# Weights of a gated block turned by DMA instead of TensorE, with a new order of the beginning

### What is the reference?

```python
# x: 4 x 1024 x 1024 f32; weight, W_q: 1024 x 1024; router: 64 x 1024; ctx: 4 x 64 x 1024
def _per_block_dequant(w):            # blocks of 128 x 128
    amax = clip(max(abs(block)), 1e-4)
    q = (w * (448 / amax)).astype(float8_e4m3fn).astype(float32)
    return q * (amax / 448)
# attention: q = LN(x) W_q^T + b_q; scores = q . router / 32, masked by itok;
# softmax over the best two of 64 sets; sum of their rows of ctx
x = x + tanh(g_xattn) * attention(layernorm(x), ctx, itok, router, W_q, b_q)
# layer: per token and block of 128 quantised in the same way
out = matmul(per_token_dequant(layernorm(x)), _per_block_dequant(weight).T).astype(bfloat16)
x = x + tanh(g_ffn) * out
```

### What was edited?

A weight group is now rounded as the tiles are: ScalarE takes a magnitude (`w_abs`), VectorE adds its maximum with a constant and takes it off again; the bf16 result goes through a DMA transpose into the place of the low part in `wt`. ScalarE writes the high part from it with the block scale, one 128 x 128 piece at a time, VectorE the low part in place. GpSimd has no weight work left and issues the loads of groups 4 to 7. The eight turns of weights on TensorE and their PSUM banks are gone; the maxima alternate between two banks. The order of all engines ahead of the loop is new, with tiles 0 and 1 of the layer product and slots 2 and 3 written out in it; six tiles are turned and scored ahead of the loop.

```diff
-            eng.tensor_tensor(qb[:, w % R2, :], w_rows[:, w, :], ec[:, w % R2, :],
-                              ALU.subtract).then_inc(w_q_done, 1)
+        def turned_q(w):
+            return wt[:, 1, :, w * P:(w + 1) * P].bitcast(BF16)
...
+            def turn_weight(w):
+                sp.wait_ge(w_q_done, w + 1)
+                sp.sem_inc(w_turn_allowed, 1)
+                sp.dma_start_transpose(turned_q(w), qb[:, w % R2, :]).then_inc(w_turned[w % R2], 16)
...
+            turn_weight(0)
+            turn_weight(1)
+            load_x(first(1))
+            load_x(first(2))
+            load_x(first(3))
+            turn_weight(2)
...
-            def w_add_magic(w):
-                pool.wait_ge(w_c_done, w + 1)
-                pool.tensor_tensor(w_rows[:, w, :], w_rows[:, w, :], ec[:, w % R2, :],
-                                   ALU.add).then_inc(w_t_done, 1)
+            def load_late():
+                for w in range(HB, OB):
+                    pool.dma_start(w_rows[:, w, :], weight[w * P:(w + 1) * P, :]).then_inc(ld_w[w], 16)
...
-            def w_dequantise(w):
+            def w_magnitude(w):
+                act.wait_ge(w_v_done, w + 1)
+                if w >= R2:
+                    act.wait_ge(w_q_done, w - R2 + 1)
+                act.activation(w_abs[:, w % R2, :], w_rows[:, w, :], ACT.Abs, scale=MAG_MUL).then_inc(w_a_done, 1)
+
+            def w_high(w):
                 act.wait_ge(wdown_done, w // HB + 1)
+                act.wait_ge(w_turned[w % R2], 16 * (w // R2 + 1))
+                q = turned_q(w)
                 for f in range(KB):
+                    ins = act.activation(wt[:, 0, f, w * P:(w + 1) * P], q[:, f, :], ACT.Copy,
                                          scale=w_down[:, w * KB + f:w * KB + f + 1])
+                ins.then_inc(w_hi_done, 1)
...
-            def w_magic(w):
-                dve.tensor_scalar(ec[:, w % R2, :].bitcast(U16), upper(w_rows[:, w, :]), UPPER_EXPONENT_BITS, None,
-                                  ALU.bitwise_and).then_inc(w_e_done, 1)
-                dve.tensor_scalar(ec[:, w % R2, :], ec[:, w % R2, :], ROUND_MUL, ROUND_MIN,
-                                  ALU.mult, ALU.max).then_inc(w_c_done, 1)
+            def w_add_magnitude(w):
+                dve.wait_ge(w_a_done, w + 1)
+                dve.scalar_tensor_tensor(out=w_rows[:, w, :], in0=w_abs[:, w % R2, :], scalar=MAG_MIN,
+                                         in1=w_rows[:, w, :], op0=ALU.max, op1=ALU.add).then_inc(w_t_done, 1)
+            def w_rounded(w):
+                dve.wait_ge(w_t_done, w + 1)
                 if w >= R2:
+                    dve.wait_ge(w_turned[w % R2], 16 * (w // R2))
+                dve.scalar_tensor_tensor(out=qb[:, w % R2, :], in0=w_abs[:, w % R2, :], scalar=MAG_MIN,
+                                         in1=w_rows[:, w, :], op0=ALU.max, op1=ALU.subtract).then_inc(w_q_done, 1)
             def w_low(w):
-                for h in range(NH):
-                    dve.tensor_tensor(wt[:, 1, ks, cols], w_banks[w % 2][h], wt[:, 0, ks, cols],
-                                      ALU.subtract).then_inc(w_lo_done, 1)
+                dve.wait_ge(w_hi_done, w + 1)
+                for f in range(KB):
+                    ins = dve.scalar_tensor_tensor(out=wt[:, 1, f, cols], in0=q[:, f, :],
+                                                   scalar=w_down[:, w * KB + f:w * KB + f + 1], in1=wt[:, 0, f, cols],
+                                                   op0=ALU.mult, op1=ALU.subtract)
...
-            turn_x(first(0))
-            turn_maxima(2)
-            w_turn(0)
...
+            scores(first(5))
+            layer(first(0), 1, 4, 20)
+            layer(first(0), 0, 20, STEPS)
+            layer(first(0), 1, 20, STEPS)
+            layer(first(1), 0, 0, 8)
+            layer(first(1), 1, 0, 12)
...
```

More of the change, by code:

```diff
@@ L173, in flamingo_block @@
         psF = [psum(f"psF{h}", [P, HALF], F32) for h in range(NH)]
-        psV = [psum(f"psV{h}", [P, HALF], F32) for h in range(NH)]
+        psV = [psum(f"psV{h}", [P, HALF], F32) for h in range(2)]
         psX = [psum(f"psX{h}", [P, KH, P], F32) for h in range(NH)]
-        psFk = [bank[:].rearrange("p (k c) -> p k c", k=KH) for bank in psF]
-        psVk = [bank[:].rearrange("p (k c) -> p k c", k=KH) for bank in psV]
-        w_banks = [psFk, psVk]
         psS = psum("psS", [P, HALF], F32)
@@ L220, in flamingo_block @@
         w_v_done = sem("w_v_done")
-        w_e_done = sem("w_e_done")
-        w_c_done = sem("w_c_done")
+        w_a_done = sem("w_a_done")
         w_t_done = sem("w_t_done")
         w_q_done = sem("w_q_done")
-        w_xd_done = [sem(f"w_xd_done{odd}") for odd in range(2)]
-        w_ct_ready = sem("w_ct_ready")
+        w_turn_allowed = sem("w_turn_allowed")
+        w_turned = [sem(f"w_turned{odd}") for odd in range(2)]
         w_hi_done = sem("w_hi_done")
@@ L358, in load_x, with load_wq @@
                 sp.dma_start(xs[:, t.place, :], x[t.place, bass.ds(row_of(t), P), :]).then_inc(x_loaded[t.place], 16)
-            for w in range(HB):
-                load_w(w)
-            for c in range(WQ_CHUNKS):
+            def load_wq(c):
                 ks = slice(c * KB // WQ_CHUNKS, (c + 1) * KB // WQ_CHUNKS)
                 sp.dma_start(wq_rows[:, ks, :], w_q.rearrange("(k p) d -> p k d", p=P)[:, ks, :]).then_inc(ld_wq[c], 16)
-            for w in range(HB, OB):
-                load_w(w)
             load_x(first(0))
-            load_x(first(1))
-            for m in range(2, R4):
-                load_x(first(m))
+            load_w(0)
+            load_w(1)
+            load_w(2)
+            load_wq(0)
+            load_w(3)
+            load_wq(1)
+            load_wq(2)
+            load_wq(3)
             def reload(t):
@@ L396, in slot @@
                 elif live(-3):
[L397 to L400, removed]
+                    store(k.plus(-3))
                 if live(-1):
-                    turn_rows(k.plus(-1))
+                    turn_high(k.plus(-1))
+                if live(-1):
+                    turn_low(k.plus(-1))
+            turn_weight(0)
[4 more added lines that the diff above has]
+            turn_weight(2)
+            turn_weight(3)
+            turn_weight(4)
+            turn_weight(5)
             reload(first(0))
-            turn_rows(first(0))
+            turn_weight(6)
             reload(first(1))
+            turn_weight(7)
+            turn_high(first(0))
+            turn_low(first(0))
+            turn_high(first(1))
+            turn_low(first(1))
+            reload(first(2))
+            reload(first(3))
+            store(first(0))
+            turn_high(first(2))
+            turn_low(first(2))
             slots(sp, slot)
@@ L502, in _ @@
             mask()
[L503 to L510, removed]
+            load_late()
             rstd_x(first(0))
-            w_rounded(3)
-            w_dequantise(2)
+            rstd_x(first(1))
+            rstd_x(first(2))
             gather(first(0))
[L515 to L521, removed]
-            rstd_x1(first(0))
[L523 to L527, removed]
+            gather(first(1))
+            rstd_x1(first(0))
+            gather(first(2))
             dequantise(first(0))
@@ L530, in _ @@
             rstd_x1(first(1))
-            gather(first(2))
+            gather(first(3))
+            rstd_x1(first(2))
+            dequantise(first(1))
+            rstd_x(first(4))
+            gather(first(4))
+            dequantise(first(2))
+            rstd_x1(first(3))
+            rstd_x(first(5))
             def slot(k, live):
@@ L679, in _ @@
             act.dma_start(g_raw[:, 1:2], g_ffn.rearrange("(a n) -> a n", a=1)).then_inc(ld_gates, 16)
+            x_cols(first(0))
             router_cols()
             w_scale_up(0)
+            bias_cols_and_gates()
+            w_magnitude(0)
             w_scale_up(1)
-            bias_cols_and_gates()
+            w_magnitude(1)
             w_scale_up(2)
             w_scale_up(3)
+            w_magnitude(2)
+            w_high(0)
+            w_high(1)
             fold_less_mean()
-            w_dequantise(1)
@@ L689, in _ @@
[L689 to L692, removed]
+            w_magnitude(3)
             x_cols(first(1))
             w_scale_up(4)
+            fold_cols()
+            w_high(2)
+            scores_rows(first(0))
+            w_magnitude(4)
+            w_scale_up(5)
+            w_scale_up(6)
             exp_second(first(0))
-            w_scale_up(5)
+            w_magnitude(5)
+            w_magnitude(6)
+            x_cols(first(2))
@@ L697, in _ @@
             scores_rows(first(1))
-            w_scale_up(6)
-            w_dequantise(3)
-            w_high(1)
+            w_scale_up(7)
+            scores_rows(first(2))
+            w_high(3)
             centre(first(0))
-            w_high(2)
+            exp_second(first(1))
+            w_magnitude(7)
             squares(first(0))
```

(212 more changed lines are left out.)

106 lines of the change are left out of this document (31 added, 75 removed).

### Where does the old version spend its time?

One profiled execution on the slowest core, in us unless ns is written; L12 is line 12 of the kernel. 1 busy time (PEld: TensorE's weight loads), 2 busy tenths in 40 slices (PEclk: granted clock), 3 DMA queues, 4 the chain that ended last, 5 costly groups with the idle time before them and its releaser, 6 DMA issues.

```text
span 499.0 us, 8381 instructions
## 1 busy us (share of the span) xinstructions
PE 439.8 (88%) x2516; PEld 235.9 (47%) x2516; DVE 432.0 (87%) x809; ACT 339.4 (68%) x727; POOL 233.8 (47%) x199
## 2 busy tenths in 40 slices
PE   1856136598999999999999999999999999999996
PEld 1345125244555555555555555555555555554442
DVE  4799999579998989999999999989999999998641
ACT  1748495557777777777777777777777777776721
POOL 6596774044444444444444444444444444444110
PEclk9969556598999999999999999999999999999999
DMA  8941220738778787777777777777777777665432
GB/s 288 409 167 47 81 85 1 210 96 222 212 215 209 210 203 215 213 210 210 210 210 210 210 210 210 210 202 215 214 210 207 211 211 208 171 162 167 112 91 84
DMA packets 89558, 92.79 MB, mean 186 GB/s; under 512 B 70908, under 2 KB 70916, under 8 KB 89540
## 3 DMA queue, kind: packets, MB, share of 16 engines
q1 hardware_dynamic: 79184, 58.73, 43.8%
q0 software_dynamic: 9216, 33.56, 21.5%
q10 hardware_dynamic: 1140, 0.28, 0.3%
HBM read 59.00 MB, written 16.78 MB: 152 GB/s over the span
## 4 chain that ended last, share of the span: by engine, by line
PE 69%; DVE 13%; issue 8%; DMA 4%; ACT 3%; POOL 2%; DVEq 1%; POOLq 0%; SPq 0%; ACTq 0%
PE psF L884 56%; PE psS L859 5%; PE psX L760 5%; DVE late L1087 2%; DMA w_rows<-in_L_ffn_weight 2%; DMA out_x<-late 1%; DVE ec L1003 1%; DMA late<-w_rows 1%; DVE w_amax L965 1%; DVE ec L1006 1%; POOL xve L487 1%; PE psT L867 1%; DVE late L1145 1%; DVE wt L1017 1%; PE psF L819 1%
## 5 line engine op out<-in xcount | busy, mean ns | idle before, releaser
L884 PE MATMUL psF<-wt,late 128*128 128x512 f16 x1536 | 350.4, 383 | 7.5 <-DMA late<-w_rows 7.3
L884 PEld LDWEIGHTS psF<-wt,late 128*128 128x128 f16 x1536 | 149.0, 99 | 178.1 <-issue 10.3
L472 POOL DMA_INDIRECT picked<-in_ctx,idx x64 | 89.2, 1394 | 172.8 <-issue 134.5
L647 ACT ACTIVATE ob<-psF,pow 128x512 bf16<-128x512 f32 x64 | 43.9, 685 | 59.1 <-PE psF L884 59.1
L487 POOL TENSOR_TENSOR xve<-qb,down 128x1024 f32<-128x1024 bf16 x32 | 60.6, 1893 | 45.7 <-DVE qb L1131 45.7
L552 ACT ACTIVATE xve<-xve,up 128x128 f32<-128x128 f32 x256 | 78.0, 390 | 0.8 <-DVE up L1114 0.7
L639 ACT ACTIVATE w_rows<-xve 128x1024 f16<-128x1024 f32 x32 | 33.8, 1057 | 49.1 <-POOL xve L487 49.1
L1087 DVE SCALAR_TENSOR_TENSOR late<-picked,prob,xs 128x1024 f32<-128x1024 f32 x32 | 46.1, 1439 | 5.4 <-DMA out_x<-late 5.2
L1145 DVE SCALAR_TENSOR_TENSOR late<-ob,gates,late 128x1024 f32<-128x1024 bf16 x31 | 40.0, 1291 | 2.8 <-ACT ob L647 2.8
L606 ACT ACTIVATE xve<-late,sum 128x1024 f32<-128x1024 f32 x32 | 36.9, 1154 | 7.8 <-DVE late L1087 7.8
L582 ACT ACTIVATE xt<-psX 128x512 f32<-128x512 f32 x64 | 34.7, 593 | 10.5 <-PE psX L760 10.5
(11 more groups left out here) (92 smaller groups left out, 397.0 us busy)
## 6 DMA issues: line engine op xcount, KB each, us to landing
xs<-in_x SPq DMA_DIRECT2D x32, 512.0 KB, 3.4
out_x<-late SPq DMA_DIRECT2D x31, 512.0 KB, 4.7
w_rows<-in_L_ffn_weight SPq DMA_DIRECT2D x8, 512.0 KB, 11.9
late<-in_L_xattn_W_q SPq DMA_DIRECT2D x4, 1024.0 KB, 13.1
picked<-in_ctx,idx POOLq DMA_INDIRECT x64, 5.2
late<-w_rows SPq DMA_TRANSPOSE x64, 3.0
out_x<-late SPq DMA_DIRECT2D x2, 256.0 KB, 2.0
r_rows<-in_L_xattn_desc_router ACTq DMA_DIRECT2D x1, 256.0 KB, 7.2
```

The costliest lines, as they stand in the source:

```text
L472: pool.indirect_dma_start(picked[:, r, j, :], None, ctx_sets.rearrange("b n d -> (b n) d"), bass.IndirectOffsetOnAxis(idx8[:, r, j:j + 1], 0),
L647: act.activation(ob[:, r, h * HALF:(h + 1) * HALF], psF[h][:], ACT.Copy, scale=pow2[:, h:h + 1]).then_inc(ob_done, 1)
L884: mm = pe.matmul(psF[h][:], part[:, r, k, :], wt[:, w, k, h * HALF:(h + 1) * HALF], start=(i == 0), stop=(i == STEPS - 1))
```

### What were the times without the change?

| what | value |
|---|---|
| profiled execution, own time / span | 500.84 us / 499.0 us |
| TensorE matmul busy | 439.8 us (88%) |
| VectorE busy | 432.0 us (87%) |
| ScalarE busy | 339.4 us (68%) |
| GpSimd busy | 233.8 us (47%) |
| layer matmuls (L884), 1536 | 350.4 us |
| turning x (L760 psX), 256 | 35.1 us |
| scores (L859), 512 | 35.5 us |
| mean granted clock of TensorE | 0.942 |

### What did the forecast say?

TensorE bounds the loop, VectorE and ScalarE the beginning up to the second tile's product. That product starting 6 us earlier and 3 us for two tiles take 9 us off 501.9, giving 493 us, range 483 to 503.

### Did it help?

Change in run time: -2.7%.

The changed kernel takes 487.37 us (median of four runs, 486.22 to 487.90) against 501.07 us before in the same comparison; the ratio is 0.9726, 95% interval 0.9698 to 0.9755. That is 13.7 us faster. The profiled execution took 486.22 us, its span is 484.4 us (before: 500.84 and 499.0).

A forecast was written before the change was run, and what follows sets the result against it.

The forecast's parts named there:

- What bounds the kernel: Loop: TensorE busy without a gap, body unchanged; the change acts only before the second tile's layer product starts, at 113.7 us before.
- VectorE's stretches: Beginning: VectorE instructions lengthened while GpSimd works on weights, first additions 2979 against 1209 ns; some 5 us come back.
- What VectorE gains in work: Beginning: eight additions and seven more roundings at 1.2 us, about 18 us; VectorE about even or a few us ahead.
- The low parts: Beginning, VectorE: weights' low parts written in 64 pieces instead of 16, an estimated 3 us more.
- ScalarE as a second bound: Ahead of the first tile's high part: ScalarE gains about 12 us, to roughly 70 us; both engines bound the beginning.
- The way from the first tile's low part to the second product: About 15 us of VectorE work plus 3 us of turning; second product starts near 107 us, 6 us earlier.
- Two tiles turned and scored ahead: Ahead of the loop: two more tiles turned and scored while TensorE would wait, about 1.6 us each, 3 us.
- The way to the other side: Weight hand-over through transfers queued behind bulk loads starts the loop some 5 us later, 507 us; chance of slower 0.12.

### Why the forecast of 493 us was right in direction and too cautious by 5.6 us

The kernel went from 501.07 to 487.37 us; the forecast was 493 us in a range of 483 to 503 us. The main cause of the measured gain is the new order of the beginning, put on weights that GpSimd no longer works on: the new weight preparation in the old order took 499.18 us, only 1.5 us less than before, and the order then gave 11.8 us. Both are needed: the kernel after with 19 idle multiplications on GpSimd, in the same new order, took 510.67 us, more than before. What the new preparation does is make room: it silences GpSimd, which frees VectorE, and spends most of that on VectorE again.

- **What bounds the kernel.** The forecast said that the loop is full on TensorE and that everything is decided before TensorE stops waiting, read as the start of the second tile's layer product. This held: from that start to the end of the span it is 385.1 to 385.6 us in the kernel before and in three variants of the new one, and 383.2 us in the kernel after.
- **VectorE's stretches, the term that was mis-sized.** The forecast gave back "some 5 us" for instructions of VectorE that are lengthened while GpSimd works, which is the excess of the three first additions of a set alone. The trace before has 22 us of it: a 1.28 us addition took 6.39 us, a 0.29 us instruction on 128 x 2 elements 5.04 us, each until GpSimd's run was over. 6.7 of the 22 us sat in the two passes that went anyway and that the forecast counted with them; the other 15.6 us are what should have stood in place of the 5. With GpSimd's weight work cut to 64 columns in the kernel before it took 484.19 us, 16.5 us less; with 19 idle multiplications put on GpSimd in the kernel after it took 510.67 us, 23.3 us more. The Trainium skill, SBUF — State Buffer, section "Who interferes with whom", says that a VectorE instruction with two inputs in SBUF contends with a GpSimd instruction that reads SBUF, that VectorE's two-port modes contend with GpSimd too, and that whoever issues first holds the shared ports for the whole instruction while the other blocks fully. The trace agrees on the blocking (the addition from 52.78 us took 6.39 us), and it was held there over three GpSimd operations, not one; reductions in such stretches kept their 1.21 us.
- **What VectorE gains in work.** Eight additions and seven more roundings at 1.2 us were forecast as 18 us: measured 9.6 + 9.6 less the one old rounding of 1.2, 18.0 us. The low parts were put at 3 us more and cost 7.2 us (64 pieces, eight of them in 2.18 us, make 17.4 us against 10.2 us), another mis-sized term, of the other sign. In sum VectorE loses 31.3 us (15.7 of passes, 15.6 of other stretches) and gains 25.2 us, 6.1 us ahead; the forecast had it about even. The low part of the first tile came at 83.05 us instead of 89.41 us, 6.4 us earlier, where 87 us was forecast.
- **ScalarE as a second bound.** The forecast gave it 12 us more work, some 70 us ahead of the first tile's high part, and had both engines bind. Measured are 9.2 us more (19.3 of pieces and 8.4 of magnitudes, less 8.8 of evictions and 9.7 of dequantisation) and 58.9 us of work ahead of that high part, which came at 77.04 us instead of 88.06 us, 6 us ahead of VectorE's low part. So at that point VectorE bound, and not both.
- **What the forecast left out.** It counted work and not the waits between engines. In the old order the new weights made VectorE wait 4.7 us for ScalarE's magnitudes and 3.6 us for its high parts, more than those 6 us: the low part of the first tile came at 92.28 us, 2.9 us later than before. The new order took both waits away. The opening was worth 5.0 us, the interleaving in the middle 3.3 us.
- **The way from the first tile's low part to the second product** was forecast as 15 us of VectorE and 3 us of turning. VectorE's part is right: 83.05 to 98.09 us, 15.0 us. The second product followed 3.1 us later, at 101.2 us, but there the sum was met partly by luck: TensorE was busy with the first tile's product and did not wait for the second tile. The forecast's own sum, 87 + 15 + 3, gives 105 us and not the 107 us that it went on with. The second product starts 12.5 us earlier, not 6: 6.4 us because the first low part comes earlier, and 6.1 us because the way behind it took 18.2 us instead of 24.3 us. GpSimd's stretches are not the reason for those 24.3 us, as with GpSimd's weight work cut the same way took 24.5 us. VectorE idled 8.9 us in it before, 6.9 us of these for a sum of scores that TensorE did behind half of the first tile's product, and 0.6 us after.
- **Two tiles turned and scored ahead**, forecast at 1.6 us each, 3 us: the step was wrong, though 2.1 us less were measured from the second product to the end. Turning and scoring took 35.1 + 35.5 us for 32 tiles before, 2.2 us a tile. But six tiles were already turned and five scored ahead of the second product, so only one scoring of 1.03 us left the full stretch. The rest is a wait: 1.2 us for ScalarE in the kernel with the new order but the old slots. Writing out the slots gave 3.5 us in all.
- **The way to the other side**, hand-over of each weight through a transfer two buffers deep, 507 us: in the kernel after VectorE waited 1.2 us and ScalarE 1.5 us for turned weights, with a median of 4.0 us (at most 8.3) from issue to landing. The transfers did not bind. The hand-over between VectorE and ScalarE did, but only with the old order, and there it cost about what the method saved.

So the 493 us are a sum of terms that were off both ways: too little gain for the stretches and for the way to the second product, too little cost for the low parts, and 3 us for two tiles of which one scoring was left to win.

Not settled: how much of the 16.5 us of the kernel with GpSimd's work cut is stretch and how much GpSimd's own place in the chain of a weight, and whether the old preparation in an order tuned like the new one would reach the same time. The order's 11.8 us are its worth with the new preparation only.

### What carries over to other kernels?

Where VectorE is the full engine, look for its instructions whose mean is far above their median while GpSimd computes, and price moving GpSimd's work away by all of that excess, not by one group of them. A rewrite that moves work between engines can be worth little in the old program order: here the new preparation alone gave 1.5 us, and the lists rewritten for it another 11.8 us. Follow one landmark on the bounding engine (here the second product's start) through each variant; if the time from it to the end stays the same, everything else is in front of it. Check in each variant that the engine still waits there: in the kernel after it had stopped waiting 14 us earlier.

### What did the runs show of the hardware that was not expected?

A VectorE instruction that meets GpSimd can be held not for one GpSimd instruction but for a run of them: 5.04 us for 128 x 2 elements beside three operations of 2.13, 1.90 and 2.12 us, and 9.70 us instead of 2.18 us for eight small pieces beside four multiplications that took 7.84 us together. Reductions (1.21 us), statistics (0.68 us for a half) and operations with one input in PSUM (0.68 us) kept their length beside such runs; a reduction from 27.78 us in the kernel before, beside a GpSimd rounding from 27.54 us, took 1.21 us.
